# First routing of a two-layer graph network: the copy of a block's transposed rows is issued before the copy of the last block's logits

## What was changed

In the first routing (`shared` false), ScalarE issues the copy of block 0 ahead of the loop, and in the loop the copy of block b+1 stands before the copy of the logits of block b. Before, the copy of block b stood directly before the logits' copy of the same block. The waits are those of before, for the block that is copied; the second routing keeps its order.

```diff
+            def whole(b):
+                act.wait_ge(S.t_done, b + 1 + BASE)
+                if b >= 2:
+                    act.wait_ge(S.l_done, b - 1 + BASE)
+                act.activation(hT[:, b % 2], psT[:, :, :], ACT.Copy).then_inc(S.hT_ready, 1)
+            if not shared:
+                whole(0)
             for b in range(NB):
-                act.wait_ge(S.t_done, b + 1 + BASE)
                 if shared:
+                    act.wait_ge(S.t_done, b + 1 + BASE)
                     act.wait_ge(S.l_done, b + BASE)
                     act.activation(hT[:, 0], psT[:, :, :], ACT.Copy).then_inc(S.hT_ready, 1)
                     act.activation(hTh[:, b], psT[:, :, :], ACT.Copy).then_inc(S.x_hi, 1)
-                else:
-                    if b >= 2:
-                        act.wait_ge(S.l_done, b - 1 + BASE)
-                    act.activation(hT[:, b % 2], psT[:, :, :], ACT.Copy).then_inc(S.hT_ready, 1)
+                elif b + 1 < NB:
+                    whole(b + 1)
                 if shared and b == 1:
                     split_w1()
                 if shared and b == 5:
                     split_w2()
                 act.wait_ge(S.l_done, b + 1 + BASE)
                 if b >= 2:
                     act.wait_ge(S.r_done, b - 1 + BASE)
                 act.activation(LT[:, b % 2], psL[:, :], ACT.Copy).then_inc(S.LT_ready, 1)
```

## The computation

```python
def _L0_ffn_ref(x, Wr, br, W1, b1, W2, b2):
    xf = x.reshape(n, d)                       # 2048 x 512, normalised
    logits = xf @ Wr.T + br                    # 8 experts
    probs = jax.nn.softmax(logits, axis=-1)
    top2_prob, top2_idx = jax.lax.top_k(probs, 2)
    comb = jnp.zeros((n, e), x.dtype).at[jnp.arange(n)[:, None], top2_idx].add(top2_prob)
    h = jax.nn.gelu(jnp.einsum('nd,edh->enh', xf, W1) + b1[:, None, :], approximate=False)
    o = jnp.einsum('enh,ehd->end', h, W2) + b2[:, None, :]
    y = jnp.einsum('ne,end->nd', comb, o)
```

## Baseline

| what | before |
|---|---|
| median of 3 runs | 2680.94 us |
| lowest to highest | 2680.63 to 2685.64 us |
| the profiled execution | 2686.56 us, its span 2684.8 us |
| TensorE busy, share of the span | 2286.9 us, 85% |
| VectorE | 1624.4 us, 61% |
| ScalarE | 1142.0 us, 43% |
| GpSimd | 1011.0 us, 38% |
| granted TensorE clock, mean | 0.922 |

### Its profile

One profiled execution on the slowest core, in us unless ns is written; L12 is line 12 of the kernel. 1 busy time (PEld: TensorE's weight loads), 2 busy tenths in 40 slices (PEclk: granted clock), 3 DMA queues, 4 the chain that ended last, 5 costly groups with the idle time before them and its releaser, 6 DMA issues. The chain is left out here.

```text
span 2684.8 us, 42304 instructions
## 1 busy us (share of the span) xinstructions
PE 2286.9 (85%) x14187; PEld 1872.3 (70%) x14187; DVE 1624.4 (61%) x2728; ACT 1142.0 (43%) x2516; POOL 1011.0 (38%) x1124
## 2 busy tenths in 40 slices
PE   5699896989879639999999959898998896897885
PEld 4698785555558438999999747787896575586771
DVE  6544483999978346666666465665212485545765
ACT  3211213999964226666666412111323221424650
POOL 0677776777762022322233141000000064305655
PEclk9799897999989869999999979899899898898995
DMA  7211554122124122314144142211200111213646
GB/s 245 82 52 36 178 188 171 49 67 71 46 91 161 69 94 94 130 57 175 50 153 153 40 159 68 59 49 31 76 25 4 61 32 30 81 32 118 193 135 196
DMA packets 110426, 255.25 MB, mean 95 GB/s; under 512 B 36856, under 2 KB 41720, under 8 KB 107712
## 3 DMA queue, kind: packets, MB, share of 16 engines
q1 hardware_dynamic: 72768, 160.60, 17.5%
q0 software_dynamic: 37232, 90.62, 10.9%
q10 hardware_dynamic: 272, 2.10, 0.2%
HBM read 248.06 MB, written 83.82 MB: 124 GB/s over the span
## 5 line engine op out<-in xcount | busy, mean ns | idle before, releaser
L2922 POOL DMA_INDIRECT rec_dram<-rec,rec_place x256 | 272.1, 1063 | 88.5 <-issue 82.5
L1966 PE MATMUL expertsA__psH<-expertsA__xh,expertsA__w1h 128*128 128x256 f32 x736 | 208.4, 283 | 9.5 <-DVE expertsA__w1l L1906 7.1
L1966 PE MATMUL expertsA__psH<-expertsA__xh,expertsA__w1l 128*128 128x256 f32 x736 | 207.4, 282 | 0.0
L1966 PE MATMUL expertsA__psH<-expertsA__xl,expertsA__w1h 128*128 128x256 f32 x736 | 207.3, 282 | 0.0
L839 DVE TENSOR_SCALAR graph_cols<-graph_number,graph_rec 128x512 f16<-128x512 f16 x384 | 194.3, 545 | 0.0
L894 PE MATMUL graph_psA<-graph_cols,graph_row 128*128 128x512 f16 x384 | 116.2, 384 | 57.3 <-DVE graph_cols L839 57.3
L1978 PE MATMUL expertsA__psY<-expertsA__w2h,expertsA__hh 128*128 128x512 f32 x368 | 148.1, 403 | 5.9 <-issue 5.9
L1966 PEld LDWEIGHTS expertsA__psH<-expertsA__xh,expertsA__w1h 128*128 128x128 f32 x736 | 140.2, 191 | 11.1 <-issue 7.3
L1978 PE MATMUL expertsA__psY<-expertsA__w2h,expertsA__hl 128*128 128x512 f32 x368 | 146.0, 397 | 0.0
L1978 PE MATMUL expertsA__psY<-expertsA__w2l,expertsA__hh 128*128 128x512 f32 x368 | 146.0, 397 | 0.0
L1864 ACT ACTIVATE expertsA__w2h<-expertsA__w 128x1024 fp32r<-128x1024 f32 x92 | 89.8, 1048 | 125.0 <-PE expertsA__psY L1978 125.0
(11 more groups left out here) (650 smaller groups left out, 7099.2 us busy)
## 6 DMA issues: line engine op xcount, KB each, us to landing
ys_dram<-expertsA__y SPq DMA_DIRECT2D x23, 512.0 KB, 2.9
ys_dram<-expertsB__y SPq DMA_DIRECT2D x23, 512.0 KB, 2.9
adj_dram<-graph_adj SPq DMA_DIRECT2D x16, 512.0 KB, 5.4
nmean_adj<-adj_dram SPq DMA_DIRECT2D x16, 512.0 KB, 3.6
av_dram<-aproj_av SPq DMA_DIRECT2D x8, 528.0 KB, 3.1
attn_v<-av_dram SPq DMA_DIRECT2D x8, 528.0 KB, 4.2
sort_owner<-key_dram SPq DMA_DIRECT2D x2, 2048.0 KB, 17.6
X<-in_x SPq DMA_DIRECT2D x1, 4096.0 KB, 33.3
```

The costliest lines, as they stand in the source:

```text
L1966: mm = pe.matmul(psH[(u * FC + f) % RING][:, 0:BLK], a[:, c, n], b[:, c], start=(c + k == 0), stop=(c == DC - 1 and k == 2))
L2922: pool.indirect_dma_start(out=G.rec_dram, out_offset=bass.IndirectOffsetOnAxis(ap=G.rec_place[:, j:j + 1], axis=0), in_=G.rec[:, j], in_of ...
```

## A guess before measuring

The first routing's loop, where TensorE and ScalarE wait in a ring, was taken to lie on the path to the end. Savings of 7.0 and 0.8 us made 7.8, some 0.5 perhaps given back: 2673.6 us, range 2668 to 2679.

## On the chip

Change in run time: -0.31%.

| what | before | after |
|---|---|---|
| median, 18 runs each | 2685.55 us | 2676.85 us |
| lowest to highest | 2679.33 to 2689.83 us | 2673.0 to 2681.7 us |
| after over before, 95% interval | | 0.9969 (0.996 to 0.9977) |
| span of the profiled execution | 2684.8 us | 2673.4 us |
| first normalised half-block to first softmax step | 39.88 us (908.33 to 948.21) | 30.17 us (906.80 to 936.97) |

The kernel became faster. The ratio and its interval, taken of 2685.55 us, are a saving of 8.3 us (6.2 to 10.7); the loop of the first routing alone is 39.88 - 30.17 = 9.71 us shorter in the two traces. It does not lie in one slice of the page of before: two slices meet at 939.7 us, inside it. The profiled spans differ by 11.4 us: 1.5 us of that had come about before the loop began (908.33 against 906.80), where the change does nothing.

A forecast was written before the change was run, and what follows sets the result against it.

The forecast's parts named there:

- its mechanism: First routing's block loop: TensorE idles 1.24 us a block for ScalarE's rows' copy; in the new order it runs under the logits.
- The pace behind the hole: First routing's loop: TensorE goes through transposes, logits and small transposes without idling, about 3.15 us a block instead of 4.35.
- what the six waits are worth: Transposes' waits for the rows' copy, without the first: 7.6 us, less 0.1 us each lost to issue, saves 7.0 us.
- block 1's wait: First wait of the transposes for the rows' copy: 1.27 us, stays, since nothing lies ahead of that copy.
- The deduction of 0.1 us each: Taken off each of the transposes' saved waits as lost to issue, 7.6 us becoming 7.0.
- the clock: Start of the loop: block 2 may start before TensorE's pace rises from half, giving back some 0.5 us.
- The end of the loop: Last logits: the 1.2 us wait becomes about 0.4 us for the copy of the logits before them, saving 0.8 us.
- The path: From the first routing's loop to the kernel's end: everything behind moves forward by what the loop saves, 7.8 us.
- The rival: Expert stage starts 7 us earlier at a lower granted clock, costing up to 19 us, near 2692 us; slower: chance 0.05.

## Review

### Why the prediction was right in its mechanism and low in two terms

**The cause.** "The loop" is here the stretch from VectorE's first normalised half-block to its first softmax step, 39.88 us before and 30.17 after. The prediction said that TensorE stood idle for 1.24 us in nearly every block because ScalarE, in the order of before, sat waiting for a block's logits in order to copy them, while the next block's transposed rows were ready behind it in the same stream. That is the main cause, and two experiments show it, beside a kernel before that took 2686.38 us in the same series. With the order of before, but the small copy of the logits given to VectorE, the blocks took 3.07 us each and the kernel 2675.66 us, 0.9964 of the time before. With the new order, but the rows' copy made to wait for the logits, TensorE again stood idle for 1.05 us a block, and the kernel took 2684.62 us, 0.9993 of the time before (0.9984 to 1.0002).

**The pace behind the hole.** About 3.15 us a block was forecast in place of 4.35, with TensorE going through without a hole. It is 3.07 us, with no idle time shown ahead of the transposes from block 2 on; block 1's wait of 1.3 us stayed, as forecast.

**The first term that was off: what the six waits are worth.** The prediction took the idle times of the transposes of six blocks, 7.6 us, and took off 0.1 us each for issue, which made 7.0. The traces give more. From block 2's transposes to block 7's it was 21.74 us (919.53 to 941.27) and is 15.33 (915.49 to 930.82), so five blocks give 6.41 us, 1.28 each; ahead of block 2 the idle time of 1.46 us and another 0.07 went. That is 7.94 us: the whole idle time, and a little more, because the stages also follow each other a few hundredths of a microsecond closer. The deduction of 0.1 us each was wrong.

**The second term that was off: the clock.** It was forecast that block 2 might start at half pace and give back 0.5 us. In the first trace of the changed kernel it started at full pace (its transposes took 1.10 us, against 1.94 for block 1), and the granted clock rose within block 0's logits, which took 2.59 us where they had taken 3.58: 0.99 us gained and none lost. That was luck in its size: in a second trace of the same kernel they took 3.17 us. Whether the change also brings the rise forward is not settled.

**The end of the loop.** The last logits waited 1.15 us for the copy of the rows, and the forecast was that a wait of about 0.4 us for the logits' copy ahead of them would take its place and 0.8 us be saved. That wait is 0.34 us, and 0.78 was saved (4.25 us from the last block's transposes to its logits before, 3.47 after).

The sum of the first trace is 7.94 + 0.99 + 0.78 = 9.71 us for the loop, where 7.3 were forecast; a second trace of the changed kernel gives 9.14. The kernel's ratio of 0.9969 is 8.3 us (6.2 to 10.7), and 2676.85 us lies within the range of 2668 to 2679, 3.25 us above the 2673.6 forecast. That is no sign of a smaller saving: the median of before had meanwhile come out 4.6 us higher in 18 runs than in the first 3, from which the forecast was reckoned, so the ratio is the better measure of the two.

**The path.** That all of it would move forward to the end held: from the first softmax step to the first expert's transposes it is 37.6 us before and 37.3 after, and from there to the end 1699.0 and 1699.1. The rival, an expert stage that starts earlier and is granted a lower clock, did not come about: 0.92 before and 0.93 after.

### What to carry to other kernels

When an engine empties two buffers in one stream, look at what stands behind each of its long waits: an instruction that waits for a late result holds up everything behind it, even if that is ready (here 4.35 us a block, and 3.07 without such a wait). Put the work whose input is ready first, or give the waiting piece to an idle engine; against the same runs of the kernel before, the new order took 0.9963 of the time and the small copy on VectorE 0.9964. The new order helped only because the work could then really run early: the same order with the rows' copy held back until the logits were done took 0.9993. The idle time that the trace shows in front of the starved engine was a fair price for the change here (7.6 us of idle time ahead of six blocks' transposes, 7.94 us gained), where the stage stood on the path; where another wait takes its place it is too high (1.15 us of idle time ahead of the last logits, 0.78 gained).

### What was not expected of the hardware

The clock's rise is not at a fixed place of the program. In six traces of four kernels TensorE's own instructions are the same up to the end of block 0's logits. Yet the granted clock rose from 0.50 to 1.00 (1.2 to 2.4 GHz) between 7.6 and 10.1 us behind the loop's start, by an estimate from its mean over 5 us: at 7.6 and 8.8 us in two traces of the changed kernel, at 9.9 and 10.1 in two of the kernel before, there 0.2 to 0.4 us after these logits had ended. The Trainium skill, page "TensorE: Matmul & The Clock Gate", section "Part 1: The HAM clock gate (the "warmup" mystery)", says that the slow clock is the default which activity lifts, and that the point of the rise varies from run to run; these traces agree, with the clock at 0.50 under the loop's first transposes, ahead of which TensorE had done nothing for 11 us, and with 1.2 us between two executions of one kernel.
